# A combine block that feeds a cross-attention: order of ScalarE's work, place of the bias, the zero fills, and who makes the low parts in a search

## The diff under test

In the combine block ScalarE makes the root and the rows of group g before the two query copies of group g - 1, and VectorE's low parts of queries move with them. The addition of the projection bias moves from GpSimd's gather loop to GpSimd in the attention (its first use of x waits for it). The zeros of the stacked keys are written by 24 DMAs of 16 partitions, only where no key row is placed, from a cleared query buffer, in place of 8 DMAs of 96 partitions; the values no longer wait for them, the first low part of a query does. The semaphores are cleared by GpSimd at the start of the routed experts and not in a block of their own. In the search VectorE makes the low parts of the weights, one in each step from the second on and two at the end, in place of GpSimd.

```diff
@@ -942,10 +942,6 @@
-                @block.gpsimd
-                def _(pool):
-                    weights.low(pool)
-
                 @block.vector
@@ -962,6 +958,8 @@
                         step.done(dve.tensor_reduce(part[:, :, :], hit[:, :, :, :], AX.X, ALU.add))
+                        if i:
+                            weights.low(dve, i - 1)
                         dve.wait_ge(self.totalled, i + 1)
@@ -969,6 +967,8 @@
                         step.then(dve.tensor_tensor(self.thr[:, :], self.thr[:, :], change[:, :], ALU.bitwise_xor))
+                    for n in (14, 15):
+                        weights.low(dve, n)
@@ -1375,6 +1375,7 @@
     names = ("L0_ffn_ew1", "L0_ffn_ew3", "L0_ffn_ew2")
+    unused = cleared_ranges(nc)
     with ExitStack() as ctx:
@@ -1430,6 +1431,8 @@
                 y_t = y_rows.rearrange("(e p j) d -> e p j d", p=P, j=NT0)
+                for a, b in unused:
+                    pool.sem_clear(range(a, b))
                 gather(0)
@@ -1621,7 +1624,6 @@
 HD1, GRP = 16, 4
-BIAS_LAG = 3
 BIG = 1.0e30
@@ -1648,7 +1650,7 @@
-def combine_to_queries(nc, io, x_sb, ident, y_rows, slot, weight, sw, inputs, ks, vm, vt, q_hi, q_lo):
+def combine_to_queries(nc, io, x_sb, ident, y_rows, slot, weight, sw, inputs, ks, vm, vt, pb, q_hi, q_lo):
@@ -1674,7 +1676,6 @@
         qbs = sb("q_bias_scaled", [P, KD])
-        pb = sb("proj_bias", [P, D])
         qf = sb("q_full", [P, 2, 512])
@@ -1692,41 +1693,29 @@
         l_stored = [sem(f"q_lo_stored{i}") for i in range(RQ)]
-        biased = sem("x_biased")
...
             def _(pool):
-                def bias(g):
-
-                    pool.wait_ge(rows_ready, g + 1)
-                    if g == 0:
-                        pool.wait_ge(pb_loaded, 16)
-                    dst = x_sb[:, g * GT:(g + 1) * GT, :]
-                    pool.tensor_tensor(dst, dst, pb[:, :].rearrange("p (o d) -> p o d", o=1).broadcast_to([P, GT, D]), ALU.add).then_inc(biased, 1)
-
                 for n in range(TT * J):
...
                                             ).then_inc(arrived[n % R], 16)
-                    if n % 8 == 7 and n // 8 >= BIAS_LAG:
-                        bias(n // 8 - BIAS_LAG)
-                for g in range(NG - BIAS_LAG, NG):
-                    bias(g)
-                pool.wait_ge(biased, NG)
...
                 sp.dma_start(pb[:, :], io["L1_xattn_proj_b"].rearrange("(o e) -> o e", o=1).broadcast_to([P, D])).then_inc(pb_loaded, 16)
-                sp.wait_ge(zeroed, 2)
-                for b in range(B):
+                sp.wait_ge(zeroed, 1)
+                for j in range(3):
                     for h in range(2):
-                        sp.dma_start(ks[0:96, b, h * 4:(h + 1) * 4].bitcast(F32).rearrange("p q h s -> p (q h s)"),
-                                     vt[0:96].rearrange("p b g w -> p (b g w)")[:, 0:8 * S]).then_inc(ks_zeroed, 16)
+                        dst = slice(j * 32 + (1 - h) * HD1, j * 32 + (2 - h) * HD1)
+                        zeros = ql[dst, :, :].bitcast(F32).rearrange("p r n -> p (r n)")[:, 0:8 * S].rearrange("p (b q s) -> p b q s", b=1, q=8)
+                        for b in range(B):
+                            sp.dma_start(ks[dst, b:b + 1, :, h, :].bitcast(F32), zeros).then_inc(ks_zeroed, 16)
@@ -1736,7 +1725,6 @@
                 sp.wait_ge(kl_done, KD)
-                sp.wait_ge(ks_zeroed, 16 * 2 * B)
                 for n in range(NU):
@@ -1746,6 +1734,7 @@
                 sp.wait_ge(placed, 16 * KD * 4 * 2 * 3)
+                sp.wait_ge(pb_loaded, 16)
                 for i in range(RQ):
@@ -1820,11 +1809,15 @@
                     normal(g)
+                    if g:
+                        query(KD * (g - 1))
                     high(g)
+                    if g:
+                        query(KD * (g - 1) + 1)
                     if 1 <= g <= 2:
                         mask(g + 1)
-                    query(KD * g)
-                    query(KD * g + 1)
+                query(KD * (NG - 1))
+                query(KD * (NG - 1) + 1)
                 act.wait_ge(masked, B)
@@ -1865,6 +1858,8 @@
                     dve.wait_ge(h_done, n + 1)
+                    if n == 0:
+                        dve.wait_ge(ks_zeroed, 16 * 6 * B)
                     if n >= RQ:
@@ -1888,6 +1883,7 @@
+                dve.memset(ql[:, :, :].bitcast(F32), 0.0).then_inc(zeroed, 1)
                 dve.memset(vt[:, :, :, :], 0.0).then_inc(zeroed, 1)
@@ -1900,10 +1896,12 @@
                             inverse(g)
+                        if m == 4 and g:
+                            query_low(KD * (g - 1))
                         if m == 6:
                             low(g)
-                    if g >= 1 and m in (2, 4):
-                        query_low(KD * (g - 1) + m // 2 - 1)
+                        if m == 7 and g:
+                            query_low(KD * (g - 1) + 1)
                     if n == 5:
@@ -1911,15 +1909,14 @@
                         if n == 9:
-                            dve.wait_ge(zeroed, 2)
-                            dve.wait_ge(ks_zeroed, 16 * 2 * B)
+                            dve.wait_ge(zeroed, 3)
                         values(n - 9)
...
                 inverse(NG - 1)
-                for n in range(KD * (NG - 2), KD * (NG - 1)):
-                    query_low(n)
+                query_low(KD * (NG - 2))
                 low(NG - 1)
+                query_low(KD * (NG - 2) + 1)
                 for n in range(KD * (NG - 1), NU):
@@ -1982,7 +1979,7 @@
-def context_attention(nc, io, x_sb, ident, q_hi, q_lo, ks, vm, vt):
+def context_attention(nc, io, x_sb, ident, q_hi, q_lo, ks, vm, vt, pb):
@@ -2017,7 +2014,7 @@
         o_made, o_done = sem("c_o_made"), sem("c_o_done")
-        y_made, y_added = sem("c_y_made"), sem("c_y_added")
+        y_made, y_added, biased = sem("c_y_made"), sem("c_y_added"), sem("c_x_biased")
@@ -2072,6 +2069,10 @@
                     pool.tensor_copy(vts[:, G % 2], vt[:, G // 2]).then_inc(v_placed, 1)
+                    if G:
+                        for g in ((0, 1) if G == 1 else (G,)):
+                            dst = x_sb[:, g * 4:(g + 1) * 4, :]
+                            pool.tensor_tensor(dst, dst, pb[:, :].rearrange("p (o d) -> p o d", o=1).broadcast_to([P, 4, D]), ALU.add).then_inc(biased, 1)
@@ -2145,6 +2146,8 @@
                     dve.wait_ge(y_made, G * 2 + (j + 1))
+                    if j == 0:
+                        dve.wait_ge(biased, G + 1)
                     dst = x_sb[:, bass.ds(G * 4 + 2 * j, 2), :]
@@ -2476,12 +2479,11 @@
-    def low(self, pool):
-        for n in range(2 * E1):
-            e, j = n // 2, n % 2
-            c = slice(e * 1024, (e + 1) * 1024)
-            pool.wait_ge(self.hi_done, n + 1)
-            pool.tensor_tensor(self.lo[j][:, c], self.stage[:, j, :], self.hi[j][:, c].bitcast(F32), ALU.subtract).then_inc(self.lo_done, 1)
+    def low(self, dve, n):
+        e, j = n // 2, n % 2
+        c = slice(e * 1024, (e + 1) * 1024)
+        dve.wait_ge(self.hi_done, n + 1)
+        dve.tensor_tensor(self.lo[j][:, c], self.stage[:, j, :], self.hi[j][:, c].bitcast(F32), ALU.subtract).then_inc(self.lo_done, 1)
@@ -2643,6 +2645,13 @@
+
+
+def cleared_ranges(nc):
+    free = sorted(nc.released_uncleared_semaphores)
+    starts = [n for n in free if n - 1 not in free]
+    ends = [n + 1 for n in free if n + 1 not in free]
+    return list(zip(starts, ends))
@@ -2698,13 +2707,13 @@
                 routed_experts(nc, io, ident, xn_rows, ids, y_rows, sw0, inputs)
-                clear_semaphores(nc)
                 sb = lambda n, s, d=F32: c3.enter_context(nc.sbuf_tensor(n, s, d))
...
                 vt = sb("values_rest", [P, B, GRP, P])
-                combine_to_queries(nc, io, x_sb, ident, y_rows, r["slot"], r["weight"], sw0, inputs, ks, vm, vt, q_hi, q_lo)
-                context_attention(nc, io, x_sb, ident, q_hi, q_lo, ks, vm, vt)
+                pb = sb("proj_bias", [P, D])
+                combine_to_queries(nc, io, x_sb, ident, y_rows, r["slot"], r["weight"], sw0, inputs, ks, vm, vt, pb, q_hi, q_lo)
+                context_attention(nc, io, x_sb, ident, q_hi, q_lo, ks, vm, vt, pb)
         both_rows = dram("xn1_and_x_rows", [TOK, 2 * D])
...
             r = {"weight": c2.enter_context(nc.sbuf_tensor("r1_slot_weight", [P, 1, TT], F32))}
```

## What the kernel has to compute

```python
x = x + _L0_ffn_ref(_layernorm(x), ...)        # 16 experts, top 2; each token adds its experts' rows
# second attention, 16 heads of 16, context of 154 rows
q = (_layernorm(x) @ q_w + q_b); kv = ctx @ kv_w + kv_b
attn = softmax(where(mask, -inf, q k^T * d ** -0.5))
x = x + (attn v) @ proj_w + proj_b
# last mixture: each of 8 experts takes its cap best tokens (a threshold per expert is searched)
pT = softmax(xt @ Wg).T;  _, top_idx = top_k(pT, T // E)
```

## Where the time went without the edit

| what | us |
|---|---|
| time before, median of 3 runs | 2818.78 (2816.91 to 2820.22) |
| the profiled execution's own time | 2821.21 |
| its span | 2819.5 |
| TensorE matmul busy | 2288.2 (81%) |
| VectorE (DVE) busy | 1874.2 (66%) |
| ScalarE (ACT) busy | 1224.0 (43%) |
| GpSimd (POOL) busy | 407.2 (14%) |

### One profiled run, no edit

How to read it: one execution, slowest core, us unless ns; L and a number is a source line. 1 busy time by engine, 2 the same in 40 slices (tenths; PEclk the granted TensorE clock), 3 DMA queues, 4 the chain that set the end, 5 groups by cost and what they waited for, 6 DMA issues and landing times. The chain is left out here.

```text
span 2819.5 us, 39104 instructions
## 1 busy us (share of the span) xinstructions
PE 2288.2 (81%) x13112; PEld 1654.0 (59%) x13113; DVE 1874.2 (66%) x3473; ACT 1224.0 (43%) x2912; POOL 407.2 (14%) x406
## 2 busy tenths in 40 slices
PE   4999999999999998388779699997455887832697
PEld 3555555555555554267668699997333444421576
DVE  6888888878877885855543355553556888777333
ACT  3444444454444442321112355553435777731132
POOL 0000000000000000200054222220651000014243
PEclk8999999999999999688889899998657999975699
DMA  3667666666766666200000544441644112042131
GB/s 99 143 150 153 149 142 154 153 143 139 155 153 142 151 152 146 100 6 0 0 1 1 123 127 130 129 130 47 167 131 88 32 37 45 1 158 82 57 98 56
DMA packets 130692, 286.84 MB, mean 102 GB/s; under 512 B 28520, under 2 KB 64347, under 8 KB 130540
## 3 DMA queue, kind: packets, MB, share of 16 engines
q1 hardware_dynamic: 112343, 240.10, 35.4%
q0 software_dynamic: 16464, 44.18, 6.3%
q10 hardware_dynamic: 1733, 0.64, 0.1%
HBM read 87.90 MB, written 37.09 MB: 44 GB/s over the span
## 5 line engine op out<-in xcount | busy, mean ns | idle before, releaser
L457 ACT ACTIVATE probs<-tile,neg_max 128x1178 f32<-128x1178 f32 x256 | 318.8, 1246 | 473.9 <-DVE neg_max L546 473.9
L546 DVE TENSOR_REDUCE neg_max<-tile 128x1 f32<-128x1178 f32 x256 | 351.6, 1374 | 159.7 <-PE tile L293 159.4
L333 PE MATMUL out_acc<-probsT,v_pair 128*64 128x256 f32 (+1 forms) x2560 | 384.4, 400 | 26.5 <-DMA probsT<-probs_blocks 26.4
L555 DVE STREAM_TRANSPOSE probs_blocks<-probs 128x1152 f32<-128x1152 f32 x256 | 342.0, 1336 | 0.0
L292 PE MATMUL tile<-k_high_low,q_high_twice 128*128 128x512 f32 (+1 forms) x768 | 291.1, 379 | 7.2 <-ACT probs L457 7.2
L293 PE MATMUL tile<-k_high_low,q_low 128*128 128x512 f32 (+1 forms) x768 | 252.4, 358 | 0.0
L333 PEld LDWEIGHTS out_acc<-probsT,v_pair 128*64 128x64 f32 (+1 forms) x2560 | 142.6, 136 | 161.6 <-issue 86.0
L292 PEld LDWEIGHTS tile<-k_high_low,q_high_twice 128*128 128x128 f32 x768 | 146.1, 190 | 118.9 <-issue 89.9
L2083 ACT ACTIVATE c_exps<-c_s,c_neg_max 128x154 f32<-128x154 f32 x512 | 193.2, 408 | 19.4 <-DVE c_neg_max L2130 17.8
L1051 POOL MEMSET ones<- 128x128 f32 x1 | 0.2, 204 | 1127.1 <-POOLq L205 1127.1
L1271 ACT ACTIVATE sh_gated<-sh_h 128x512 f32<-128x512 f32 x64 | 38.3, 599 | 285.3 <-PE sh_h L1172 285.3
(11 more groups left out here) (441 smaller groups left out, 5538.7 us busy)
## 6 DMA issues: line engine op xcount, KB each, us to landing
probsT<-probs_blocks SPq DMA_DIRECT2D x768, 144.0 KB, 3.7
probsT<-probs_blocks SPq DMA_DIRECT2D x256, 160.0 KB, 3.0
ex_stage<-in_L_ffn_ew SPq DMA_DIRECT2D x48, 512.0 KB, 3.8
y_rows<-ex_y POOLq DMA_DIRECT2D x16, 640.0 KB, 3.2
q_stack<-q_hi SPq DMA_DIRECT2D x16, 512.0 KB, 8.7
w_stage<-in_L_ffn_W SPq DMA_DIRECT2D x16, 512.0 KB, 3.9
x_sb<-in_x SPq DMA_DIRECT2D x4, 1024.0 KB, 13.6
xn_rows<-ln_rows SPq DMA_DIRECT2D x8, 512.0 KB, 2.8
```

The costliest lines, as they stand in the source:

```text
L333: ins = pe.matmul(outp[h * DH:(h + 1) * DH, 0:256], v[0:rows(c), (t // 4) % 2, c, h * DH:(h + 1) * DH], pT[0:rows(c), t % 2, :, c, 2 * h:2 ...
L457: act.activation(probs[:, n % PROBS, 0:KEYS], tile[(5 * t + j) % 2][:, 0:KEYS], ACT.Exp, bias=neg_max[:, t % 2, j:j + 1], accum_out=sums[: ...
L546: dve.tensor_reduce(neg_max[:, t % 2, j:j + 1], tile[(5 * t + j) % 2][:, 0:KEYS], AX.X, ALU.max, negate=True).then_inc(maxed, 1)
L555: dve.transpose(pb[:, t % 2, :, 0:KC - 1, j, :].rearrange("p b c r -> p c b r"), probs[:, n % PROBS, 0:(KC - 1) * P].rearrange("p (c b r) ...
```

## Expected

The prediction took the combine block's serial ring through ScalarE as the bound; its terms -24, -12, -5, +8 and -2 summed to -35 us, about 2784 us, range 2769 to 2803.

## On the chip

Run time went down by 1.3%.

The changed kernel takes 2783.66 us (median of 4 runs, 2781.93 to 2786.39), against 2819.50 us (2816.91 to 2826.65) before: ratio 0.987, 95% interval 0.9854 to 0.9885, or 35.8 us less. The prediction was 2784 us.

What follows compares the result with a forecast made beforehand.

Steps and rivals of the forecast that it cites:

- the main term: Combine block: ScalarE's rows before the query copies close the serial ring earlier; seven periods give back about 3.4 us each, -24.
- the other four terms: Combine block's start -12 us, semaphore clearing moved -5, bias additions in the attention +8, low parts in the search -2.
- The period: Combine block, rows to rows: 14.9 us before, about 11 after; seven periods give back about 3.4 us each, -24.
- the new ring: Combine block: VectorE about 4.3 us, rows 2.1, transposes 2.1, high parts 1.1, low parts 1.3; about 11 us.
- eight gathers without the bias addition fit just inside: Combine block, GpSimd's queue: eight gathers without the 2.39 us bias need 10 to 11 us, just inside about 11.
- The start of the block: Combine block's start: no 3.56 us wait for zeros, half the bytes beside the gathers, less one more memset; -12 us.
- half the bytes of zeros would let the first gathers land in time: Combine block's start: gathers arrived late behind twice the bytes; counted with the removed wait in -12 us.
- The clearing of semaphores: Between stages: the separate clearing block, part of 13.01 us, moves into the experts' prologue; -5 us.
- the 13.01 us gap before the first gather: Between stages: the separate clearing block is part of these 13.01 us; moving it gives -5 us.
- The attention: Attention: eight bias additions of 2.39 us can hold VectorE up; ScalarE is fullest there, so half counted, +8 us.
- The search: Search: loses stretches where GpSimd holds VectorE, but VectorE takes the low parts and waits for the first weight; -2 us.

## Review

### Why the sum came out right, and which of its terms did not

The sum of the prediction was -35 us and the kernel became 35.8 us faster. The mechanism of the main term was right; the other four terms were off in size, and that the sum came so close is luck: the errors cancelled.

**The main cause is the order of ScalarE's work in the combine block.** With only the old order put back into the changed kernel it took 2807.6 us, 24.0 us more. Before, ScalarE made a group's two query copies ahead of the next group's root and rows, so transposes, splits, queries and copies ran one behind the other: in a middle group 14.89 us from rows to rows in the trace, 10.24 us after. Seven periods, from the low parts of the first group to those of the last, fell from 102.2 to 74.8 us, 14.6 and 10.7 us each on average, and the combine block by 33.1 us.

**The period (forecast -24, measured -27.4).** The prediction put the old period at 14.9 us and added the new ring to about 11; it ran at 10.24 in the middle groups and 11.3 to 11.9 in the last three. By these figures a period gives back 3.9 us and seven give 27; the 3.4 us and the 24 that it wrote do not follow from them. Two steps were smaller than counted: VectorE's part from the low parts to the next rows took 3.9 us and not 4.3, and a group's eight transposes took 1.09 us and not 2.1. Before the change they took 1.97 us in every group, at a granted clock of 0.50 (1.2 GHz); after it, in six of the last seven groups, 1.09 to 1.10 us, at 1.00 (2.4 GHz). That is no rival to the order: with the slow transposes a group's low parts began 5.25 us behind its rows, with the fast ones 5.08 us, because VectorE was still busy with adds. In the middle groups VectorE waited only 1.5 us of each 10.25, so a further cut of GpSimd's queue or of ScalarE's part alone would soon meet VectorE's own work (an estimate from these rows: 8.7 us a group).

The prediction also said that eight gathers without the bias addition fit just inside. That is a condition, and three runs show it: the new order alone, with the bias still in GpSimd's queue, gave seven periods of 87.0 us, the changed kernel with the bias put back 87.0 us too, and the old order without the bias 99.7 us. The order is worth 15.2 us with the bias in the queue and 24.9 us without it; taking the bias out is worth 2.5 us under the old order (in a pair of kernels that differ in the zero fills, the clearing and the search as well) and 12.2 us under the new one. Neither part has a price of its own: in total time the new order alone gave 14.7 us, and the bias put back cost 10.3 us.

**The start of the block (forecast -12, measured -5.8 in the traces).** The first low parts came 37.9 us behind the first gather before and 32.1 after. The step that failed is that half the bytes of zeros would let the first gathers land in time. The wait of 3.56 us was gained in full, but the gathers brought only the other 2.2. Over the first 26 us the bytes of the hardware queue fell from 4.11 to 2.29 MB, its packets rose from 1554 to 4155, and its share of the DMA engines only fell from 61.3 to 56.9%; a gather's landing went from 9.1 to 6.1 us. With the fills held back until the ninth gather was added, median landing in the block's first 18 us fell from 5.9 to 3.5 us and the first rows came 3.5 us sooner, which shows that the fills still held the gathers up; the gain was then lost in a wait of 8.1 us for those fills, and the block took 2.3 us more. With the old fills put back the kernel took 2.5 us more, its combine block 5.0. The runs don't separate the short packets, the 16 partitions that each fill reaches, and the longer issuing (18.2 us for 24 fills, 11.0 us for 8). The Trainium skill, page "SBUF — State Buffer", section "Door 1: The DMA port swizzle", says that a transfer's rate depends on how many of the memory's ports its partitions reach; no run here tests that.

**The clearing of semaphores (forecast -5, measured -0.9, in the traces alone).** The step that failed is the reading of the 13.01 us gap before the first gather as being largely the clearing block. The gap is 12.02 us without it; the gather behind the experts' first load starts 1.3 us after it, 0.7 before. What fills the other 12 us was not tried.

**The attention (forecast +8, measured +0.1).** The step that failed is the charge for eight bias additions of 2.39 us that can hold VectorE up, counted by half because ScalarE is fullest there. By busy time it is not: of 352.1 us before, VectorE was busy 273.0, TensorE 272.0 and ScalarE 254.8. The holding-up is real: beside a bias addition VectorE's 0.26 us operation took 2.42 us, and ScalarE then waited 1.94 us. By this row the trace agrees with the Trainium skill, page "SBUF — State Buffer", section "SBUF: two separate sides", which says that the port pair shared by VectorE and GpSimd is held for a whole instruction and the other engine blocks. But the stage took 352.1 us before, 352.2 after and 353.2 with the bias taken out again. Over all profiled executions it took 352.1 to 353.8 us in the three without the bias and 352.2 to 355.0 us in the five with it. Over the attention one wait of ScalarE for transposes shrank meanwhile. Before (total, times, longest):

```profile
ACT c_probsT L2089 <- PE c_t L2219: 47.4, 30, 2.7
ACT c_exps L2083 <- DVE c_neg_max L2130: 17.4, 8, 14.2
ACT c_probsT L2089 <- PE c_t L2221: 14.8, 14, 1.3
```

After:

```profile
ACT c_probsT L2090 <- PE c_t L2222: 50.0, 30, 2.7
ACT c_exps L2084 <- DVE c_neg_max L2131: 14.5, 13, 1.9
ACT c_probsT L2090 <- PE c_t L2224: 3.8, 3, 1.4
```

There are two readings. In one the loop has waits of one engine for another in every step, and a held operation moves them rather than adds to them. In the other the hold costs time and a faster TensorE gives it back: its granted clock in the attention was 0.92 in all three executions without the bias and 0.93 to 0.95 in the five with it, and VectorE was busy 285 us in place of 273. Among the five, the stage was shortest at 0.95 (352.2 us) and longest at 0.93 (355.0). No run separates the two.

**The search (forecast -2, measured -1.0 between the profiled kernels).** With the low parts back on GpSimd the kernel took 6.3 us more and the stage 4.5 us more, but the kernel before was 2.1 us slower beside that run as well, and two other profiled kernels with the low parts on GpSimd took 162.4 and 162.3 us for the stage, against 161.0 to 162.4 us in the five with them on VectorE. Whether the term was too small or too large stays open. Each low part costs VectorE 1.22 us, of which 0.71 us lie in a wait that was there anyway; before, a GpSimd operation held a VectorE operation up to 2.28 us.

By the traces, the start and the clearing were over-valued by 6.2 and 4.1 us and the search by 1; the period was under-valued by 3.4 and the attention charged 8 that it did not cost. These balance, which the forecast could not know. The two stages whose code was not changed differ by another 4.5 us between the two profiled executions.

### What to carry to other kernels

When a loop over groups is one serial ring, look for the engine that does the last group's tail ahead of the next group's head: here two copies moved behind the next group's rows cut the average period from 14.6 us to 10.7, once the bias addition was gone from GpSimd's queue as well. Then add up the queue that feeds the ring before trusting the new period: GpSimd's eight gathers and one addition took 12.8 us, and both had to go under the ring for the full gain. Do not price a DMA fill by its bytes alone: here half of them left the DMA engines nearly as busy. And before charging a stage for an operation that is held up, measure the stage with and without it, and read the granted clock beside the time.

### What the runs showed of the hardware that was not expected

- With 44% fewer bytes in the queue of the fills (2.29 for 4.11 MB in 26 us), but 2.7 times the packets, it used nearly the same share of the DMA engines (56.9 for 61.3%).
- A GpSimd addition of 2.4 to 2.8 us stretched a VectorE operation from 0.26 to 2.42 us, six times in the steady part of the attention, and the stage's time did not move (352.2 us with, 353.2 us without) while TensorE's granted clock in it was 0.95 in place of 0.92.
- Eight transposes took 1.97 us at a granted clock of 0.50 in all groups of the old order, where TensorE had idled 4.9 us or more ahead of them (4.1 us in one), and 1.09 to 1.10 us in six of the last seven groups of the changed kernel, where it had idled 0.6 to 1.3 us.
- The landing of a gather in the changed kernel grew from a median of 4.5 us (2000 to 2026 us) to 7.2 us (2034 to 2060 us) while GpSimd issued them at the same pace; with a ring of eight slots VectorE then waited 5.5 us for them in that window, and the periods rose from 10.2 to over 11 us. Whether the stores of the queries beside them cause it was not tried.
